# A decoder: its 64-expert feed-forward stage rewritten with tokens along the free axis

### What does this kernel compute?

```python
x = x + ffn(layernorm(x))                      # in: 2048 tokens of 128

scores = sigmoid(x @ gate_w.T)                 # 64 per token
sc = scores + gate_bias[None, :]
group_scores = top_k(sc.reshape(T, 8, 8), 2)[0].sum(-1)      # the 4 best groups of 8 are kept
...
tw = take_along_axis(scores, tidx, axis=1)     # the 8 best experts in them
tw = tw / (tw.sum(-1, keepdims=True) + 1e-20) * 2.5
for each expert e:
    y += tw_dense[:, e] * ((silu(x @ We_gate[e]) * (x @ We_up[e])) @ We_down[e])
y += (silu(x @ Ws_gate) * (x @ Ws_up)) @ Ws_down
```

### What was edited?

The three parts become one, `routed_ffn`. It goes through 4 groups of 512 tokens, each in 33 units of 128 hidden columns (2 experts; the last unit is the shared expert with zeros), 132 units in all. Now the weights are the stationary operand and 512 tokens the moving one, for gate, up and down alike: the hidden values lie with hidden columns on the partitions, so they go into the down product as they are, and the down product of 33 units adds up to the group's output with its width on the partitions. At the end of a group that output is copied by ACT and turned back by four transposes.

The experts' weights now have to be spread over partitions. For each group they are turned by four transposes, copied, stored to a scratch tensor in DRAM (64 rows of 512), and from there each unit loads a 128 x 512 tile (256 KB) in which two rows are repeated 64 times each; a ring of 6 tiles holds them. DVE multiplies gate by up, and 9 units later the result by that tile; the down product follows 11 units after the gate product. The normalization, the logits and the choice of the experts (cut into 9 pieces, each on 4 batches) of the next group are put between the units of the current one; those of the first group stand at the start, the pieces of its choice between its first 9 units.

```diff
@@ -1492,84 +1492,299 @@
-def grouped_gate(nc, layer, aT, wT, gate_bias, lower, combine):
...
+def routed_ffn(nc, layer, x, zT, w, consts, scratch):
     E, GR = 64, 8
     EG = E // GR
+    GB = 4
+    GROUPS = NB // GB
+    CH = E // 2 + 1
+    N = GROUPS * CH
+    LAG = 11
+    RING, CRING, SRING = 13, 6, 3
+    WEIGH = LAG - 2
     with ExitStack() as ctx:
         m = Names(nc, ctx, layer)
...
+        share = m.sb("share", [P, CRING, 512])
+        Gp = [m.ps(f"gate_ps{i}") for i in range(2)]
+        Up = [m.ps(f"up_ps{i}") for i in range(2)]
+        Y = [m.ps(f"y{i}") for i in range(2)]
+        Z, L = m.ps("Z"), m.ps("L")
...
+        landed = [m.sem(f"landed{i}") for i in range(CRING)]
...
+        def at(n):
+            return divmod(n, CH)
+        def weighed(n):
+            g, c = at(n)
+            return g * (CH - 1) + min(c, CH - 1)
+        def part(i):
+            return slice(i * P, (i + 1) * P)
+        def group_at(n, c):
+            if n < 0:
+                return None
+            g, k = at(n)
+            return g + 1 if k == c and g + 1 < GROUPS else None
+        @block.gpsimd
+        def _(pool):
+            for g in range(GROUPS):
+                pool.wait_ge(spread_ready, g + 1)
+                nc.gpsimd.tensor_tensor(rstd[:, :], spread[:, :], consts["mhalf"][:, 0:GB],
+                                        ALU.pow).then_inc(rstd_ready, 1)
+        @block.sync
+        def _(sp):
+            for g in range(GROUPS):
+                sp.wait_ge(turnedw_ready, g + 1)
+                sp.dma_start(scratch[:, g * 512:(g + 1) * 512], turnedw[:, :]).then_inc(stored, 16)
+                sp.wait_ge(stored, 16 * (g + 1))
+                for c in range(CH - 1):
+                    i = g * (CH - 1) + c
+                    wait(sp, h_ready, i - CRING + 1)
+                    rows = bass.AP(tensor=scratch.tensor, offset=scratch.offset + 2 * c * NB * P + g * 512,
+                                   ap=[[NB * P, 2], [0, E], [1, 512]])
+                    sp.dma_start(share[:, i % CRING, :], rows).then_inc(landed[i % CRING], 16)
         @block.tensor
         def _(pe):
+            def turn_z(g):
+                pe.wait_ge(z_ready, GB * (g + 1))
+                wait(pe, out_ready, g - 1)
+                for j in range(GB):
+                    last = nc.tensor.transpose(Z[:, part(j)], z[:, j, :], consts["ident"][:, :])
+                last.then_inc(zT_full, 1)
+            def logits(g):
+                pe.wait_ge(zT_ready, g + 1)
+                wait(pe, turnedw_ready, g)
+                for j in range(GB):
+                    last = nc.tensor.matmul(L[:, j * E:(j + 1) * E], zT[:, part(g * GB + j)], w["gw"],
+                                            start=True, stop=True)
+                last.then_inc(logit_full, 1)
+            def turn_weights(g):
+                pe.wait_ge(combine_ready, g + 1)
+                for j in range(GB):
+                    last = nc.tensor.transpose(L[0:E, part(j)], combine[:, j, :], consts["ident"][:, :])
+                last.then_inc(turnedw_full, 1)
+            def turn_out(g):
+                pe.wait_ge(yT_ready, g + 1)
+                wait(pe, zT_ready, min(g + 1, GROUPS))
+                for j in range(GB):
+                    last = nc.tensor.transpose(Z[:, part(j)], yT[:, part(j)], consts["ident"][:, :])
+                last.then_inc(out_full, 1)
+            turn_z(0)
+            logits(0)
+            for n in range(N + LAG + 1):
+                if n < N:
+                    g, c = at(n)
+                    src, cols = zT[:, g * 512:(g + 1) * 512], part(c)
+                    if c == 0:
+                        pe.wait_ge(zT_ready, g + 1)
+                    wait(pe, gate_ready, n - 1)
+                    nc.tensor.matmul(Gp[n % 2][:, :], w["gate"][:, cols], src, start=True, stop=True).then_inc(gate_full, 1)
+                    wait(pe, product_ready, n - 1)
+                    nc.tensor.matmul(Up[n % 2][:, :], w["up"][:, cols], src, start=True, stop=True).then_inc(up_full, 1)
+                if n == LAG - 2:
+                    turn_weights(0)
+                if LAG <= n < N + LAG:
+                    g, c = at(n - LAG)
+                    if c == 0:
+                        wait(pe, yT_ready, g - 1)
+                    if c < CH - 1:
+                        pe.wait_ge(h_ready, weighed(n - LAG) + 1)
+                    else:
+                        pe.wait_ge(product_ready, n - LAG + 1)
+                    nc.tensor.matmul(Y[g % 2][:, :], w["down"][:, part(c)], h[:, (n - LAG) % RING, :],
+                                     start=(c == 0), stop=(c == CH - 1)).then_inc(down_done, 1)
+                if n > LAG and at(n - LAG - 1)[1] == CH - 1:
+                    turn_out(at(n - LAG - 1)[0])
+                if (g := group_at(n, 14)) is not None:
+                    turn_z(g)
+                if (g := group_at(n, 16)) is not None:
+                    logits(g)
+                if (g := group_at(n, 31)) is not None:
+                    turn_weights(g)
         @block.scalar
         def _(act):
+            def take_z(g):
+                act.wait_ge(zT_full, g + 1)
+                nc.scalar.copy(zT[:, g * 512:(g + 1) * 512], Z[:, :]).then_inc(zT_ready, 1)
+            def score(g):
+                act.wait_ge(logit_full, g + 1)
+                wait(act, combine_ready, g)
+                nc.scalar.activation(scores[:, :, :], L[:, 0:GB * E].rearrange("p (b e) -> p b e", e=E),
+                                     ACT.Sigmoid).then_inc(scores_ready, 1)
+            def take_weights(g):
+                act.wait_ge(turnedw_full, g + 1)
+                wait(act, stored, 16 * g)
+                nc.scalar.copy(turnedw[:, :], L[0:E, :]).then_inc(turnedw_ready, 1)
+            def take_out(g):
+                act.wait_ge(down_done, (g + 1) * CH)
+                wait(act, out_full, g)
+                nc.scalar.copy(yT[:, :], Y[g % 2][:, :]).then_inc(yT_ready, 1)
+            take_z(0)
+            score(0)
+            for n in range(N + LAG + 1):
+                if n < N:
+                    act.wait_ge(gate_full, n + 1)
+                    wait(act, product_ready, n - SRING + 1)
+                    nc.scalar.activation(gate[:, n % SRING, :], Gp[n % 2][:, :], ACT.Silu).then_inc(gate_ready, 1)
+                if n > LAG and at(n - LAG - 1)[1] == CH - 1:
+                    take_out(at(n - LAG - 1)[0])
+                if n == LAG - 2:
+                    take_weights(0)
+                if (g := group_at(n, 14)) is not None:
+                    take_z(g)
+                if (g := group_at(n, 16)) is not None:
+                    score(g)
+                if (g := group_at(n, 31)) is not None:
+                    take_weights(g)
         @block.vector
         def _(dve):
             v = nc.vector
+            link = chain(dve, own)
+            def statistics(g):
+                for j in range(GB):
+                    v.bn_stats(stats[:, j, :], x[:, g * GB + j, :]).then_inc(stats_ready, 1)
+                for j in range(GB):
+                    dve.wait_ge(stats_ready, g * GB + j + 1)
+                    v.bn_aggr(mv[:, j, :], stats[:, j, :]).then_inc(mv_ready, 1)
+                dve.wait_ge(mv_ready, GB * (g + 1))
+                wait(dve, rstd_ready, g)
+                v.tensor_scalar(spread[:, :], mv[:, :, 1], LN_EPS, None, ALU.add).then_inc(spread_ready, 1)
+            def scaled(g):
+                dve.wait_ge(rstd_ready, g + 1)
+                wait(dve, zT_full, g)
+                for j in range(GB):
+                    v.tensor_scalar(z[:, j, :], x[:, g * GB + j, :], mv[:, j, 0:1], rstd[:, j:j + 1],
+                                    ALU.subtract, ALU.mult).then_inc(z_ready, 1)
+            by_group = [t[:, :, :].rearrange("p b (g e) -> p (b g) e", e=EG) for t in (biased, a, c4)]
+            spread_to = [t[:, :].unsqueeze(2).to_broadcast([P, GB * GR, EG]) for t in (top, second, rank, cnt)]
+            ones, others = (gsum[:, :].rearrange("p (b g) -> p b g", g=GR).unsqueeze(k).to_broadcast([P, GB, GR, GR])
+                            for k in (3, 2))
+            wide = [t[:, :, :].rearrange("p b (g e) -> p b g e", e=GR) for t in (a, c4)]
+            def choose(g, piece):
+                if piece == 0:
+                    dve.wait_ge(scores_ready, g + 1)
+                    link(v.tensor_tensor(biased[:, :, :], scores[:, :, :],
+                                         w["gb"].unsqueeze(1).to_broadcast([P, GB, E]), ALU.add))
+                    link(v.tensor_reduce(top[:, :], by_group[0], AX.X, ALU.max))
+                    link(v.tensor_tensor(by_group[1], by_group[0], spread_to[0], ALU.is_equal))
...
+                if piece == 8:
+                    link(v.tensor_scalar(total[:, :], total[:, :], 2.5, None, ALU.mult))
+                    wait(dve, turnedw_full, g)
```

(108 more changed lines are left out.)

### What did one profiled run look like?

How to read it: one execution, slowest core, us unless ns; L and a number is a source line. 1 busy time by engine, 2 the same in 40 slices (tenths; PEclk the granted TensorE clock), 3 DMA queues, 4 the chain that set the end, 5 groups by cost and what they waited for, 6 DMA issues and landing times. The chain is left out here.

```text
span 3427.7 us, 67550 instructions
## 1 busy us (share of the span) xinstructions
PE 2989.1 (87%) x24092; PEld 2213.0 (65%) x24092; DVE 2145.8 (63%) x5295; ACT 1328.5 (39%) x2674; POOL 832.3 (24%) x1204
## 2 busy tenths in 40 slices
PE   7588597979989499999998599788999879699998
PEld 5366364648867367667887499534999457455555
DVE  3277464269976544445664677398854556488885
ACT  3133132425544133334554255301544124455554
POOL 1276552000014100000000200165200444243342
PEclk9899698989999699999999699899999569799999
DMA  1100000000010000000000100000000000000000
GB/s 44 49 2 2 27 2 1 0 5 1 0 77 3 26 1 0 0 0 23 1 0 30 43 6 4 9 0 0 0 1 4 0 35 3 1 1 1 1 1 13
DMA packets 8352, 35.90 MB, mean 10 GB/s; under 512 B 1216, under 2 KB 5840, under 8 KB 6608
## 3 DMA queue, kind: packets, MB, share of 16 engines
q1 hardware_dynamic: 8144, 33.09, 2.6%
HBM read 32.02 MB, written 1.06 MB: 10 GB/s over the span
## 5 line engine op out<-in xcount | busy, mean ns | idle before, releaser
L2378 POOL TENSOR_TENSOR L3f_spots<-L3f_spots,L3f_value 128x256 bf16<-128x256 bf16 x256 | 168.7, 695 | 262.6 <-DVE L3f_spots L2536 262.6
L2490 ACT ACTIVATE L3f_expd<-L3f_A,L3f_offset 128x512 f32<-128x512 f32 x256 | 162.2, 684 | 136.2 <-PE L3f_A L2398 136.2
L1952 DVE TENSOR_TENSOR L1f_h<-L1f_gate,L1f_up_ps 128x512 f32<-128x512 f32 x144 | 92.7, 644 | 181.9 <-ACT L1f_gate L1924 181.2
L2554 DVE SCALAR_TENSOR_TENSOR L3f_gated<-L3f_B,L3f_expd 128x1024 f32<-128x1024 f32 x128 | 156.6, 1224 | 67.2 <-ACT L3f_expd L2490 59.2
L1890 PEld LDWEIGHTS L1f_y<-weights,L1f_hT 128*128 128x128 f32 x1056 | 138.9, 192 | 59.3 <-issue 59.3
L1877 PE MATMUL L1f_gate_ps<-weights,L1f_src 128*128 128x512 f32 (+1 forms) x288 | 138.8, 564 | 31.2 <-POOL L1f_src L1863 31.2
L2398 PE MATMUL L3f_A<-weights,L3f_simsT 64*128 64x512 f32 x512 | 147.4, 651 | 6.2 <-ACT L3f_expd L2490 6.1
L2024 PE MATMUL L2f_values_up<-weights,L2f_values_src 128*128 128x512 f32 x256 | 128.3, 628 | 19.2 <-POOL L2f_values_src L1994 9.9
L2418 PE MATMUL L3f_W<-ident,L3f_gated 128*128 128x128 f32 x1024 | 141.2, 281 | 1.2 <-DVE L3f_gated L2554 1.2
L1890 PE MATMUL L1f_y<-weights,L1f_hT 128*128 128x128 f32 x1056 | 140.9, 275 | 0.0
L1924 ACT ACTIVATE L1f_gate<-L1f_gate_ps 128x512 f32<-128x512 f32 x144 | 81.0, 563 | 153.1 <-PE L1f_up_ps L1878 153.1
(11 more groups left out here) (678 smaller groups left out, 7817.8 us busy)
## 6 DMA issues: line engine op xcount, KB each, us to landing
weights<-in_w_L_ffn SPq DMA_DIRECT2D x1, 6432.0 KB, 17.9
weights<-in_w_L_ffn SPq DMA_DIRECT2D x1, 4644.0 KB, 13.7
weights<-in_w_L_ffn SPq DMA_DIRECT2D x1, 2837.0 KB, 9.7
weights<-in_w_L_attn SPq DMA_DIRECT2D x1, 2244.5 KB, 8.9
weights<-in_w_L_attn SPq DMA_DIRECT2D x1, 2112.0 KB, 7.9
weights<-in_w_L_ffn SPq DMA_DIRECT2D x1, 1996.0 KB, 8.4
weights<-in_w_L_xattn SPq DMA_DIRECT2D x1, 1890.0 KB, 7.0
x<-in_x SPq DMA_DIRECT2D x1, 1024.0 KB, 4.8
```

The lines of the kernel that those rows point to most:

```text
L1952: nc.vector.tensor_tensor(h[:, r % ring, 0:n], gate[:, r % ring, 0:n], Up[r % 2][:, 0:n], ALU.mult).then_inc(gated_ready, 1)
L2378: nc.gpsimd.tensor_tensor(spots[:, g, :, :], spots[:, g, :, :], value[:, g, :].unsqueeze(1).to_broadcast([P, nk, K]), ALU.mult).then_inc(s ...
L2490: nc.scalar.activation(expd[:, p % 2, i, :], A[:, i, :], ACT.Exp, bias=offset[:, b % 2, h:h + 1]).then_inc(exp_ready, 1)
L2554: v.scalar_tensor_tensor(gated[:, p % 2, :, :], B[:, :, :], K + 0.5, expd[:, p % 2, :, :], ALU.is_gt, ALU.mult).then_inc(gated_ready, 1)
```

### How long did it take before?

| | |
|---|---|
| time, median of 3 runs | 3425.56 us (3424.86 to 3426.16) |
| the profiled execution: time, span | 3429.53 us, 3427.7 us |
| mean granted clock of TensorE, share of full speed | 0.921 |
| busy over the span: PE, PEld, DVE, ACT, POOL | 87%, 65%, 63%, 39%, 24% |
| read from HBM, written | 32.02 MB, 1.06 MB |

### Did it help?

The kernel now needs 7.7% more time.

The changed kernel takes 3689.43 us (3686.61 to 3692.98) against 3425.86 us before (a fourth run is added to the three of the table): the ratio is 1.0768, with a 95% interval of 1.0749 to 1.0787. The forecast was 3347 us. The profiled execution has a span of 3691.1 us, 263 us more than before.

What follows compares the result with a forecast made beforehand. The prediction took PE to bound the layer: 341 us for 132 units plus 9, 13, 3, 6 and 5 us made 377 us, 79 us less than before, so 3347 us for the kernel, with a range of 3328 to 3385 us.

Steps and rivals of the forecast that it cites:

- the rate of the loads: In L1f's units: a 256 KB tile should keep up with one every 2.58 us, since 1024 KB landed in 5.6 us.
- the first store and load: At the start of the changed layer: 6 us added for the first store and load of the weights.
- waits and the end: In the changed layer: 5 us added for waits and the layer's end.
- The way to the other side: Tile loads repeating two rows run on few engines or queue up: 3.6 us a tile, about 3475 us; slower, chance 0.07.
- compute side: PE's work in the layer: 132 units at 2.58 us, 341 us, plus 9 us for transposes and logit matmuls.
- the part ahead: Normalization and choice before the expert units: about 13 us of 50 stays for the first group, the rest under PE's work.
- close to PE's pace: DVE in units with a choice piece: 1.4 us plus 1.0 to 1.5, about PE's 2.58; a few us may be lost.
- That one DRAM row is read 64 times: Rival for the tile loads: such reads are slow in themselves, 5.27 us a tile even when split; no chance given.
- the queue's issue rate or packet rate: Rival for the tile loads: the queue limits by packets or issues, 5.27 us a tile or more when split; no chance given.

### Why was the prediction wrong?

**The main cause.** Each 256 KB tile of spread weights is loaded by a transfer whose source has an outermost dimension of 2 (two rows, each repeated 64 times), and such a transfer did the work of only two of the 16 DMA engines: their busy share was 0.13, two of its packets were under way at once for 90% of the time (three for 9%), and a tile came every 5.27 us at 50 GB/s, while PE had 2.58 us of work for it. DVE waited 483.9 us for tiles, and PE and ACT behind it. Loaded as two transfers with 64 outermost, same bytes and same rows, the kernel took 3334.8 us instead of 3689.4, a ratio of 0.9734 to the kernel before in place of 1.0768.

The Trainium skill, "DMA: Bandwidth & Descriptors", section "Why a DMA increments its semaphore by 16 and not by 1", states this rule: a transfer issued from SP uses the largest number of engines up to 16 that divides the slowest dimension (other than 1) of both access patterns, and each engine taking part posts one increment of the semaphore. By it, this tile gets 2. The runs agree: busy shares of 0.13, 0.26 and, where the engines were not the limit, 0.33 with an outermost dimension of 2, 4 and 64 in the source; small packets that fit 2, 4 and 16 for each transfer. No run varied the destination's side alone.

**The step that failed** was the rate of the loads. The prediction took it by size from a transfer of 1024 KB that landed in 5.6 us, and concluded that 256 KB every 2.58 us with six in flight should keep up; so its sum held 6 us for the first store and load and 5 us for waits and the end, and nothing for tiles that come late, where DVE then waited 483.9 us. The transfer of 1024 KB has 128 partitions outermost, and the trace of the kernel before shows what that gave it: a DMA share of 0.91 and 271 GB/s (the last two columns) in the middle of it.

```profile
129.50:132.00 2.50, 0.00 (x0) 0.00 (x0) 0.00 (x0) 0.00 (x0) 0.00 (x0) 1.00 0.91 271
```

The shape of the access pattern, not the size, set the rate: 256 KB took 5.27 us at a share of 0.13, nearly as long as 1024 KB did there. With six tiles in flight at that rate, the ring could hide latency but add no rate.

**The way to the other side was named, and held for too unlikely and sized too low.** The prediction gave the case that the repeated rows run on few engines or queue up 3.6 us a tile, 3475 us for the kernel and a chance of 0.07. The first half of it, few engines, was the right mechanism. No row stood behind the 3.6 us, and by its own terms (132 units, 1.02 us more each) the case comes to about 3481 us. The tile took 5.27 us, so that 128 of them make 675 us of the layer's 723, and the time came out at 3689 us. With 5.27 us for these 128 units the prediction's sum gives about 3691 us; that this is so near is partly luck, since its compute side alone was some 12 us too high. The outermost dimension of 2 stands in the diff, and the rows of the trace had no transfer of that shape from which to take a rate; that was a reason for a larger chance, not for the rate of the nearest row.

**What was right.** The compute side of the sum holds once the tiles come in time. With two transfers for each tile PE was busy 300 of 300 us (1200 to 1500 us) at full clock, with gate, up and down in each unit, and the layer took 367.5 us (1137.4 to 1504.9 us) where the prediction had summed 377. What was too high was mostly the part ahead: 7 us from the first statistics to the first expert matmul, where 13 had been set aside. The kernel then took 3334.8 us, inside the range of 3328 to 3385 us that the prediction had set. DVE, which the prediction took to be close to PE's pace in units with a piece of the choice, was busy 181 of those 300 us and cost PE no time that the profile shows there.

**What the other parts did.** That one DRAM row is read 64 times is no cause: with 64 different rows inside an outermost dimension of 2 (the tiles then hold other weights than the layer needs) the kernel took 3688.5 us, and DVE waited 484.0 us. Nor is the queue's issue rate or packet rate: with 4 rows outermost (other weights again), one transfer and 128 packets of 2 KB for a tile as before, a tile came every 2.64 us and the kernel took 3358.7 us; twice the number of transfers was faster still.

### What carries over to other kernels?

Before a load that spreads rows over partitions is costed by its size, look at the outermost dimension of its access pattern: here a dimension of 2 gave 50 GB/s and one of 4 gave 97, the work of two and of four of the 16 engines. In a profile the sign is a DMA share that stays at a small multiple of one sixteenth (0.13 here) while everything waits for tiles. More buffers should not mend it, though no run tried them: the queue already waited 445 us for a tile to come free. Splitting the load so that a large dimension stands outermost did. A kernel that looks 8% slower can hide a change that is 2.7% faster: the change of layout saved all that it promised, once the pattern of one load no longer held it up.

### What was not expected of the hardware?

- A 2 KB packet took 82 ns of one engine in a transfer with 2 outermost, whether it read one row 64 times or 64 different rows (an estimate: 5.27 us for 64 packets in both). With 4 outermost it was the same: 2.64 us for 32 packets. The packet records give a median of 84 ns with 2, 4 and 64 outermost alike: what the outermost dimension changed was how many packets ran side by side.
- The lower clock cost nothing here. In the changed kernel PE had gaps in every unit and was granted a mean of 0.85 of full speed from 1200 to 1800 us, where the two matmuls of a gate product took 1.91 us in some units and 1.02 in others; with only the loads split it was 1.00 from 1200 to 1500 us. The slower units were not what made the layer long, since the tiles came every 5.27 us either way. A slow pair of the changed kernel:

```profile
1453.79 1.91 PE L1614 MATMUL L1f_gate_ps<-zT,weights 128*128 128x512 f32 x2
```
